# Low halves of the experts' weights computed by GpSimd in three pieces, from scaled weights that ScalarE writes back in place

## The chip, the cores and the metric

The kernel runs on one core of a Trainium2 chip. Its time is the device time of one execution in microseconds (us), as the median of several runs. The engines of the core are TensorE (PE, matmuls), VectorE (DVE), ScalarE (ACT), GpSimd (POOL) and SyncE (SP, which here only issues DMAs). Each engine takes its own instructions strictly in the order of the program; they meet through semaphores.

## The reference

16 sequences of 512 tokens with 256 features pass a gated state-space block and then a mixture of 8 experts, of which each token takes 2:

```python
x = L0_attn_x                                             # (16, 512, 256)
x = x + ssm_block(layernorm(x), W_in, W_out, A_log, B, C, ln_in, ln_out)
x = x + ffn(layernorm(x), w1, w2, router_w)
# ffn, for each token: probs = softmax(x @ router_w.T); the best 2 of 8 experts
h = einsum('td,eid->tei', x, w1)                          # w1 (8, 1024, 256)
y = h[..., 512:] * silu(h[..., :512])
out = einsum('tei,ehi,te->th', y, w2, combine)            # w2 (8, 256, 512)
```

In the block, the input projection gives a state half and a gate half; the state half is clipped and runs through a linear recurrence over the tokens, is multiplied by tanh(gate), projected back, clipped and layer-normalised.

## The kernel before, in words

**Precision.** float32 values enter TensorE as pairs of float16: a high half (the value scaled by a power of two and rounded to float16) and a low half (the scaled value minus the high half). A product is three matmuls: high by high, high by low, low by high. For the experts' weights these halves are made on the chip, once, in the tiles `w1h`, `w1l`, `w2h`, `w2l`, which hold all 8 experts.

**Preparing one expert** e takes these steps. SyncE loads w1 of the expert (128 x 2048 float32) into `stage[(e+1) % 2]` and w2 (128 x 1024) into `stage2[e % 2]`; from expert 2 on it first waits until the low halves of expert e-2 are written, since the buffers are used again. ScalarE squares both with a sum (`weight_squares`, lines 651 and 654; the squares are left for the moment in the place of the low halves), TensorE adds the sums over partitions (`weight_sums`, lines 1319 and 1322, the latter reads the squares in `w1l` and ends with the semaphore `s_unit`), VectorE makes a power-of-two scale out of them (`weight_scale`), ScalarE writes the high halves as a scaled copy to float16 (`weight_high`, lines 660 and 662), and VectorE writes the low halves, `stage * scale - high` in one operation each (`weight_low`, lines 926 and 930). After the last expert VectorE computes `output_bounds`.

**Order.** The whole kernel is a software pipeline written out by hand over a grid of sections, 12 to a step. A table `AT` gives the section of each operation for sequence 0, and the same operation for sequence b stands 12 b sections later. Expert preparation has a table of its own, `WEIGHTS_AT`, with 6 sections from one expert to the next, so each step of 12 sections prepares an even and an odd expert. Sections are not times: they only set the order in which each engine's instructions stand in its queue. Within a section each engine has a fixed order of its own. The expert tiles (71 tiles of 256 rows) start at section 95, after all weights are prepared.

In one step, what matters around the change is this. VectorE takes statistics of the next input (line 827, then `var`, line 838); GpSimd turns the variance into 1/sqrt and the mean's factor (`roots`, three operations of 128 x 4 at lines 586, 587 and 588); ScalarE normalises the input (`xhat`), TensorE transposes and projects it into the two banks `PG`, ScalarE reads these out (`projected`, line 696), VectorE clips (lines 863 and 867), scans (line 875, three operations) and multiplies by the gate (line 882, three), ScalarE and VectorE split the product into halves (lines 703 and 888), TensorE projects back (`unproject`, lines 1253 to 1255), VectorE clips the result in two halves (line 961), takes statistics (`var`, line 969), GpSimd computes the roots of the output, ScalarE normalises `o`, VectorE multiplies by the gain (line 892), adds the residual (line 899), takes statistics again (`var`, line 907), GpSimd computes the roots of the residual, ScalarE normalises the rows into `rbuf` (line 643), TensorE transposes them (line 1267) and computes the router, VectorE picks the experts and their places, and GpSimd scatters the rows to memory with eight indirect DMAs (line 576). GpSimd also issues a DMA that adds the bias to the residual (line 594).

GpSimd's queue in one step, by section within the step: 7 bias, 8 roots of the input and then roots of the output, 9 roots of the residual, 1, 3 and 4 scatters of 3, 3 and 2 DMAs. VectorE's `weight_low` stands at section 6 (even expert, between the first and the second clip of the output) and at section 0 (odd expert, ahead of the scans). ScalarE's `weight_high` stands at section 3 (even) and 9 (odd, between the normalisation of `o` and that of the input).

Of the kernel before, what the change touches and what calls it, by code (L numbers as in the profile page):

```python
# [45 lines left out]
def build(nc, x, w_in_t, w_out_t, a_log, b_in, c_out, g_in, bias_in, g_out, bias_out,  # L46
# [45 lines left out]
        "turn_r_1": 48, "copy_r_1": 49, "router": 49, "logits": 52, "exponentials": 53, "choose": 55,  # L92
        "ranks": 55, "place": 59, "scatter_0": 61, "scatter_1": 63, "scatter_2": 64, "list_tiles": 65,
    }
    WEIGHTS_AT = {"load": 30, "squares": 37, "scale": 39, "low": 42}
    WEIGHTS_EVERY = 6
    TILES_IN_STEP = [0, 0, 0, 2, 4, 4, 4, 4, 4, 3, 4, 3, 5, 4, 3, 5, 4, 4, 14]
    TILES_FROM = 59
# [6 lines left out]
    def due(name, at):  # L105

        b, rest = divmod(at - AT[name], SECTIONS)
        return (b,) if rest == 0 and AHEAD.get(name, 0) <= b < NB else ()

    def weights_due(name, at):  # L110

        e, rest = divmod(at - WEIGHTS_AT[name], WEIGHTS_EVERY)
        return (e,) if rest == 0 and (1 if name == "load" else 0) <= e < E else ()
# [44 lines left out]
    with ExitStack() as ctx:  # L158
# [6 lines left out]
        def sem(name):  # L165
            return ctx.enter_context(nc.semaphore(name))
# [181 lines left out]
        s_w_sum = sem("s_w_sum")  # L348
        s_w_scale = sem("s_w_scale")
        s_w_chain = sem("s_w_chain")  # L350
        s_w1_h = sem("s_w1_h")
        s_w1_l = sem("s_w1_l")
        s_w2_h = sem("s_w2_h")
# [78 lines left out]
        def w1_part(part, e):  # L432
            return part[:, :, bass.ds(e * I2, I2)]

        def w2_part(part, e):
            return part[:, :, bass.ds(e * D, D)]
# [13 lines left out]
        def _(sp):  # L450
# [7 lines left out]
            def load_w1(e):  # L458
                i = (e + 1) % 2
                if e == 1:  # L460
                    sp.wait_ge(s_wi_gain, KD)
                    sp.wait_ge(s_bias_mm, 1)
                if e >= 2:
                    sp.wait_ge(s_w1_l, e - 1)
                sp.dma_start(stage[i][:, :, :], w1_rows[e]).then_inc(s_stage[i], 16)

            def load_w2(e):
# [80 lines left out]
        def _(pool):  # L548
# [41 lines left out]
            def add_bias(b):  # L590
                if b == 0:
# [2 lines left out]
                pool.dma_start(xb[b % NX][:], bout[:].unsqueeze(1).to_broadcast([P, CT, D]),  # L594
                               accum_op=ALU.add).then_inc(s_resb[b % NX], 16)

            def add(j):
                i, n = j % 2, j % TB
                if j in (v[0] for v in PASS_TILES.values()):
                    for b in range(placed_by[j] - NX + 1, placed_by[j] + 1):  # L600
                        if b >= 0:
                            pool.wait_ge(s_out[b % NX], 16 * (b // NX + 1))
                pool.wait_ge(s_yout, j + 1)
                if j >= 1:
                    pool.wait_ge(s_add[1 - i], 16 * NG * ((j - 1) // 2 + 1))
                for g in range(NG):
                    pool.indirect_dma_start(  # L607
                        out=out_rows, out_offset=bass.IndirectOffsetOnAxis(ap=tb_token[n][:, g, :], axis=0),
                        in_=y_out[i][:, g, :], in_offset=None,
                        bounds_check=T - 1, oob_is_err=False, compute_op=ALU.add).then_inc(s_add[i], 16)  # L610

            roots(0, 0, s_a_var, s_a_rstd, s_xhat)

            for at in GRID:
                for b in due("bias", at):
                    add_bias(b)
                for b in due("root_x", at):
                    roots(b, 0, s_a_var, s_a_rstd, s_xhat)
                for b in due("scatter_2", at):
                    scatter(b, 6, 2)  # L620
                for b in due("root_r", at):
                    roots(b, 2, s_r_var, s_r_rstd, s_r)
                for b in due("scatter_1", at):
                    scatter(b, 3, 3)
                for b in due("scatter_0", at):
                    scatter(b, 0, 3)
                for b in due("root_out", at):
                    roots(b, 1, s_c_var, s_c_rstd, s_norm)
                for j, third in thirds(at, 1):
                    if third == 2 and j >= 2:  # L630
                        add(j - 2)
# [7 lines left out]
        def _(act):  # L639
# [17 lines left out]
            def weight_high(e):  # L657
                i, i2 = (e + 1) % 2, e % 2
                act.wait_ge(s_w_scale, e + 1)
                act.activation(w1_part(w1h, e), stage[i][:], ACT.Copy,  # L660
                               scale=w_scale[e % 2][:, 0:1].bitcast(F32)).then_inc(s_w1_h, 1)
                act.activation(w2_part(w2h, e), stage2[i2][:], ACT.Copy,
                               scale=w_scale[e % 2][:, 1:2].bitcast(F32)).then_inc(s_w2_h, 1)

            def normed_x(b):
                if b >= 1:
# [149 lines left out]
        def _(dve):  # L816
# [101 lines left out]
                dve.tensor_scalar(w_scale[e % 2][:], half_exp[:], -float(1 << 23), float(204 << 23),  # L918
                                  ALU.mult, ALU.add).then_inc(s_w_scale, 1)

            def weight_low(e):
                i, i2 = (e + 1) % 2, e % 2
                dve.wait_ge(s_w_scale, e + 1)
                dve.wait_ge(s_unit, e + 1)
                dve.wait_ge(s_w1_h, e + 1)
                dve.scalar_tensor_tensor(out=w1_part(w1l, e), in0=stage[i][:],
                                         scalar=w_scale[e % 2][:, 0:1].bitcast(F32),
                                         in1=w1_part(w1h, e), op0=ALU.mult, op1=ALU.subtract).then_inc(s_w1_l, 1)
                dve.wait_ge(s_w2_h, e + 1)
                dve.scalar_tensor_tensor(out=w2_part(w2l, e), in0=stage2[i2][:],  # L930
                                         scalar=w_scale[e % 2][:, 1:2].bitcast(F32),
                                         in1=w2_part(w2h, e), op0=ALU.mult, op1=ALU.subtract).then_inc(s_w2_l, 1)

            def output_bounds():

                ch = Chain(dve, s_bound_chain)
# [110 lines left out]
            def rows_turned(j):  # L1047
                dve.wait_ge(s_xa[j % XA], 16 * QUADS * (j // XA + 1))
                if j == 0:
                    dve.wait_ge(s_w1_l, E)  # L1050
                else:
                    dve.wait_ge(s_xtl, j)
                dve.transpose(xtf.rearrange("p k (b t) -> p b k t", t=B32), xa[j % XA][:, :, :, :]).then_inc(s_turn, 1)
# [120 lines left out]
            for at in GRID:  # L1174
                for e in weights_due("scale", at):
                    weight_scale(e)
                for e in weights_due("low", at):
                    weight_low(e)
                    if e == E - 1:
                        output_bounds()  # L1180
                for b in due("low_x_0", at):
                    x_low(b, 0)
                for b in due("low_x_1", at):
                    x_low(b, 1)
                for b in due("clip_out_1", at):
                    out_clip(b, 1)
                for b in due("place", at):
                    place(b)
                for b in due("stats_out", at):
                    out_stats(b)  # L1190
                for b in due("gain", at):
                    gain(b)
                for b in due("residual", at):
                    residual(b)
                for b in due("clip_in", at):
                    clip_in(b)
                for b in due("logits", at):
                    logits_less_max(b)
                for b in due("list_tiles", at):
                    if b in PASS_TILES:  # L1200
                        list_tiles(b)
                for b in due("choose", at):
                    choose(b)
                for b in due("stats_r", at):
                    residual_stats(b)
                for b in due("stats_x", at):
                    input_stats(b)
                for b in due("clip_out_0", at):
                    out_clip(b, 0)
                for b in due("clip_gate", at):  # L1210
                    clip_gate(b)
                for b in due("low_z", at):
                    z_low(b)
                for b in due("gated", at):
                    gated(b)
                for b in due("scan", at):
                    scan(b)
                for t in thirds_in.get(at, ()):
                    for j, part in sorted((j, ("turn", "low").index(part)) for part, j in turned_with.get(t, ())):
                        (rows_low if part else rows_turned)(j)  # L1220
                    if t >= 2:
                        tile_third(*divmod(t - 2, 3))
# [4 lines left out]
        def _(pe):  # L1227
# [167 lines left out]
            for at in GRID:  # L1395
# [32 lines left out]
                for j, third in thirds(at, 0):  # L1428
                    if third == 0:
                        if j == 0:  # L1430
                            pe.wait_ge(s_w1_l, E)
                            pe.wait_ge(s_w2_l, E)
                            pe.wait_ge(s_y_inv, 1)
                        pe.wait_ge(s_tiles, listed(j))
                    if third < 2:
                        hidden(j, third, expert(j))
                    elif j >= 1:
                        combined(j - 1, expert(j - 1))
# [36 lines left out]
```

## Time and profile before

| | |
|---|---|
| median of 3 runs | 988.13 us (988.13, 988.31, 984.45) |
| the profiled execution | 984.99 us, span 983.2 us |
| PE busy | 874.7 us (89%) |
| DVE busy | 730.0 us (74%) |
| ACT busy | 575.6 us (59%) |
| POOL busy | 499.2 us (51%) |
| granted TensorE clock, mean | 0.931 of full speed |

The span reaches from the first to the last instruction. Busy time counts only the instructions' own time, without their waits. A granted clock of 1.0 is full speed.

### The profile page before, as it was taken

What the parts mean: (1) busy time and instruction counts of PE and PEld (TensorE: products, weight loads), DVE (VectorE), ACT (ScalarE), POOL (GpSimd) and SP (SyncE); (2) the same over time, 40 slices, a digit from 0 to 9 for tenths busy, and PEclk for the clock granted to TensorE, in tenths of its full rate; (3) what the DMA queues carried; (4) which work ended last, traced back from release to release, by engine and by line L of the source; (5) the groups of instructions that cost most, each with busy time, mean ns of one, the idle gap of its engine ahead of it and who ended that gap; (6) DMA issues with size and microseconds to landing.
All of it is one profiled execution on the core that took longest, in us unless ns stands there. A gap on an engine that the chain in (4) does not pass through costs nothing.

```text
span 983.2 us, 25517 instructions
## 1 busy us (share of the span) xinstructions
PE 874.7 (89%) x7033; PEld 701.8 (71%) x7033; DVE 730.0 (74%) x1866; ACT 575.6 (59%) x963; POOL 499.2 (51%) x454
## 2 busy tenths in 40 slices
PE   4847648569899999999999999999999999999994
PEld 3434525436787887778777887788878888888883
DVE  5778797878979797979788978878776655555551
ACT  4686576446656666675757576755555544455441
POOL 3031653633546574748384756655756534343333
PEclk9858667578999999999999999999999999999997
DMA  7352552433365445644654555445646565434410
GB/s 255 71 175 86 152 188 50 109 81 84 94 94 122 77 108 91 140 81 90 108 117 82 114 97 100 94 77 96 105 89 114 93 137 87 71 58 63 70 21 0
DMA packets 160195, 96.86 MB, mean 99 GB/s; under 512 B 105664, under 2 KB 153664, under 8 KB 160064
## 3 DMA queue, kind: packets, MB, share of 16 engines
q0 software_dynamic: 35040, 42.63, 25.2%
q1 hardware_dynamic: 125024, 52.59, 22.2%
q8 instruction: 69, 1.13, 0.5%
q14 instruction: 62, 0.51, 0.2%
HBM read 41.73 MB, written 46.88 MB: 90 GB/s over the span
## 4 chain that ended last, share of the span: by engine, by line
PE 56%; DVE 20%; ACT 8%; issue 6%; POOL 3%; DVEq 3%; ACTq 1%; DMA 1%; SPq 1%; POOLq 0%
PE HB L1351 9%; PE HB L1354 9%; PE HB L1352 9%; PE HB L1366 4%; PE HB L1368 4%; PE HB L1370 4%; DVE stats L827 3%; PE PM L1276 2%; DVEq L1061 2%; ACT rbuf L643 2%; PE PG L1308 2%; DVE stage L1066 2%; PE PU L1253 2%; PE PG L1309 2%; PE PG L1311 2%
## 5 line engine op out<-in xcount | busy, mean ns | idle before, releaser
L607 POOL DMA_INDIRECT out<-stage,tb x142 | 230.8, 1626 | 170.1 <-ACT stage L736 110.8
L1351 PE MATMUL HB<-stage,w1h 128*128 128x256 f16 x1136 | 281.4, 274 | 5.8 <-issue 2.8
L1352 PE MATMUL HB<-stage,w1h 128*128 128x256 f16 x1136 | 281.3, 274 | 0.0
L1354 PE MATMUL HB<-stage,w1l 128*128 128x256 f16 x1136 | 218.5, 274 | 0.0
L1066 DVE SCALAR_TENSOR_TENSOR stage<-HB,up_scale,stage 128x512 f32<-128x512 f32 x142 | 106.3, 748 | 145.3 <-ACT stage L719 101.9
L586 POOL TENSOR_TENSOR rstd<-var,mhalf 128x4 f32<-128x4 f32 x48 | 65.9, 1373 | 257.3 <-DVE var L907 130.6
L576 POOL DMA_INDIRECT placed_rows<-rbuf,slot x128 | 153.7, 1200 | 41.3 <-issue 36.7
L727 ACT CAST stage<-stage 128x512 f16<-128x512 f32 x142 | 87.4, 615 | 136.7 <-DVE stage L1066 136.7
L719 ACT ACTIVATE stage<-HB,w_inv 128x512 f32<-128x512 f32 x142 | 97.4, 686 | 72.9 <-PE HB L1354 60.7
L1351 PEld LDWEIGHTS HB<-stage,w1h 128*128 x1136 | 111.9, 98 | 28.2 <-issue 11.2
L1352 PEld LDWEIGHTS HB<-stage,w1h 128*128 x1136 | 111.8, 98 | 16.6
L1354 PEld LDWEIGHTS HB<-stage,w1l 128*128 x1136 | 111.9, 98 | 13.7
L1073 DVE TENSOR_TENSOR stage<-stage,stage 128x512 f16<-128x512 f32 x142 | 95.4, 672 | 8.6 <-ACT stage L727 6.1
L1366 PE MATMUL HB<-w2h,stage 128*128 x568 | 86.6, 274 | 4.3 <-DVE stage L1073 3.8
L1368 PE MATMUL HB<-w2h,stage 128*128 x568 | 86.0, 274 | 0.0
L1370 PE MATMUL HB<-w2l,stage 128*128 x568 | 85.6, 274 | 0.0
L1308 PE MATMUL PG<-xT,wih 128*128 128x512 f16 x192 | 79.9, 416 | 4.8 <-DVE xT L955 3.8
L1309 PE MATMUL PG<-xT,wih 128*128 128x512 f16 x192 | 80.2, 418 | 0.0
L696 ACT ACTIVATE xs<-PG,pbias,wi_inv 128x512 f32<-128x512 f32 x48 | 36.2, 775 | 52.5 <-PE PG L1311 52.5
L1366 PEld LDWEIGHTS HB<-w2h,stage 128*128 128x128 f16 x568 | 55.3, 99 | 14.2 <-issue 6.1
L736 ACT ACTIVATE stage<-HB,out_scale 128x256 f32<-128x256 f32 x142 | 59.1, 467 | 7.4 <-PE HB L1370 6.6
L1311 PE MATMUL PG<-xT,wil 128*128 128x512 f16 x192 | 63.3, 414 | 0.0
(195 smaller groups left out, 1573.6 us busy)
## 6 DMA issues: line engine op xcount, KB each, us to landing
xa<-placed_rows SPq DMA_DIRECT2D x284, 64.0 KB
xb<-x SPq DMA_DIRECT2D x16, 512.0 KB, 4.3
stage<-w_t SPq DMA_DIRECT2D x8, 1024.0 KB, 5.0
xb<-bout POOLq DMA_DIRECT2D x16, 512.0 KB, 6.2
out<-xb SPq DMA_DIRECT2D x16, 512.0 KB, 3.0
stage<-w_t SPq DMA_DIRECT2D x8, 512.0 KB, 5.8
placed_rows<-pad_row SPq DMA_DIRECT2D x9, 266.0 KB, 3.9
out<-stage,tb POOLq DMA_INDIRECT x142, 3.9
```

Of the source, the lines that this page charges most:

```text
L576: pool.indirect_dma_start(out=placed, out_offset=bass.IndirectOffsetOnAxis(ap=slot[par][:, k, c:c + 1], axis=0), in_=rbuf[par][:, c, :], i ...
L607: pool.indirect_dma_start(out=out_rows, out_offset=bass.IndirectOffsetOnAxis(ap=tb_token[n][:, g, :], axis=0), in_=y_out[i][:, g, :], in_o ...
L719: act.activation(act_tile[:, cs, :], gate_bank(j, h)[:, :].rearrange("p (k q) -> p k q", k=2), ACT.Silu, scale=w1_inv[:, bass.ds(expert(j) ...
L1066: dve.scalar_tensor_tensor(out=act_tile[:, cs, :], in0=up_bank(j, h)[:, :].rearrange("p (k q) -> p k q", k=2), scalar=up_scale[:, bass.ds( ...
L1308: pe.matmul(bank[:, :], wih[:, k, cols], xT[:, k, :], start=(k == 0), stop=False)
L1309: pe.matmul(bank[:, :], wih[:, k, cols], xT[:, KD + k, :], start=False, stop=False)
L1351: pe.matmul(out_ap, w1h[:, k, cols], xt[i][:, k, :], start=(k == 0), stop=False)
L1352: pe.matmul(out_ap, w1h[:, k, cols], xt[i][:, KD + k, :], start=False, stop=False)
L1354: ins = pe.matmul(out_ap, w1l[:, k, cols], xt[i][:, k, :], start=False, stop=(k == KD - 1))
L1366: pe.matmul(out_ap, yth[i][:, k, rows], w2_part(w2h, e)[:, k, :], start=(k == 0), stop=False)
L1368: pe.matmul(out_ap, ytl[i][:, k, rows], w2_part(w2h, e)[:, k, :], start=False, stop=False)
L1370: ins = pe.matmul(out_ap, yth[i][:, k, rows], w2_part(w2l, e)[:, k, :], start=False, stop=(k == KI - 1))
```

## The change

`weight_high` on ScalarE now first writes the scaled float32 weights back into the staging tiles in place, and then copies them to float16 as the high halves, with a wait for its own write-backs (`s_w_full`) between. The low halves are then a plain subtraction, staging tile minus high half. It moves from VectorE to GpSimd, in three operations of 128 x 1024: each of the two halves (k = 0, 1) of w1, and w2. They stand at sections 42, 43 and 44 of the table, and in each section ahead of GpSimd's other work. The semaphore `s_w1_l` now counts two for each expert.

```diff
-    WEIGHTS_AT = {"load": 30, "squares": 37, "scale": 39, "low": 42}
+    WEIGHTS_AT = {"load": 30, "squares": 37, "scale": 39, "low": 42, "low_0": 42, "low_1": 43,
+                  "low_2": 44}
...
                 if e >= 2:
-                    sp.wait_ge(s_w1_l, e - 1)
+                    sp.wait_ge(s_w1_l, KD * (e - 1))
...
+            def weight_low(e, k):
+                i = (e + 1) % 2
+                pool.wait_ge(s_unit, e + 1)
+                pool.wait_ge(s_w1_h, e + 1)
+                pool.tensor_tensor(w1_part(w1l, e)[:, k, :], stage[i][:, k, :], w1_part(w1h, e)[:, k, :],
+                                   ALU.subtract).then_inc(s_w1_l, 1)
+
+            def weight2_low(e):
+                pool.wait_ge(s_w2_h, e + 1)
+                pool.tensor_tensor(w2_part(w2l, e), stage2[e % 2][:], w2_part(w2h, e), ALU.subtract).then_inc(s_w2_l, 1)
...
             for at in GRID:
+                for k in range(KD):
+                    for e in weights_due(f"low_{k}", at):
+                        weight_low(e, k)
+                for e in weights_due("low_2", at):
+                    weight2_low(e)
                 for b in due("bias", at):
...
                 act.wait_ge(s_w_scale, e + 1)
-                act.activation(w1_part(w1h, e), stage[i][:], ACT.Copy,
-                               scale=w_scale[e % 2][:, 0:1].bitcast(F32)).then_inc(s_w1_h, 1)
-                act.activation(w2_part(w2h, e), stage2[i2][:], ACT.Copy,
-                               scale=w_scale[e % 2][:, 1:2].bitcast(F32)).then_inc(s_w2_h, 1)
+                act.activation(stage[i][:], stage[i][:], ACT.Copy,
+                               scale=w_scale[e % 2][:, 0:1].bitcast(F32)).then_inc(s_w_full, 1)
+                act.activation(stage2[i2][:], stage2[i2][:], ACT.Copy,
+                               scale=w_scale[e % 2][:, 1:2].bitcast(F32)).then_inc(s_w_full, 1)
+                act.wait_ge(s_w_full, 2 * e + 1)
+                act.copy(w1_part(w1h, e), stage[i][:]).then_inc(s_w1_h, 1)
+                act.wait_ge(s_w_full, 2 * e + 2)
+                act.copy(w2_part(w2h, e), stage2[i2][:]).then_inc(s_w2_h, 1)
...
             for at in GRID:
                 for e in weights_due("scale", at):
                     weight_scale(e)
-                for e in weights_due("low", at):
-                    weight_low(e)
-                    if e == E - 1:
-                        output_bounds()
+                if weights_due("low", at) == (E - 1,):
+                    output_bounds()
```

VectorE's `weight_low` is removed, and the waits of VectorE and TensorE for all low halves count `KD * E`.

## Rows read from the trace of the kernel before

**Rows 1.** Windows: engines' busy us (instructions), granted clock, DMA share, GB/s.
```profile
core 0: us, PE busy (x) PEld busy (x) DVE busy (x) ACT busy (x) POOL busy (x), PEclk, DMA share, GB/s
90.00:120.00 30.00, 18.14 (x108) 12.02 (x105) 23.77 (x57) 21.09 (x29) 18.44 (x16) 0.66 0.47 143
...
840.00:940.00 100.00, 100.00 (x919) 89.63 (x917) 53.18 (x90) 48.99 (x90) 40.06 (x26) 1.00 0.42 61
```

**Rows 2.** Chain of waits, 62 to 104 us: start, length, engine, tile, line.
```profile
97.86 2.34 POOL mr L587
...
100.28 2.20 POOL nmr L588
```

**Rows 3.** GpSimd's timeline, 30 to 215 us: start, length, operation [idle before <-releaser].
```profile
50.40 1.64 POOL L586 TENSOR_TENSOR rstd<-var,mhalf 128x4 f32<-128x4 f32 x1 [7.28 <-DVE var L969]
...
88.46 1.01 POOL L586 TENSOR_TENSOR rstd<-var,mhalf 128x4 f32<-128x4 f32 x1 [8.59 <-DVE var L969]
...
89.82 0.20 POOL L588 TENSOR_TENSOR nmr<-mr,minus 128x4 f32<-128x4 f32 x1
96.78 1.01 POOL L586 TENSOR_TENSOR rstd<-var,mhalf 128x4 f32<-128x4 f32 x1 [6.76 <-DVE var L907]
...
114.81 1.41 POOL L594 DMA_DIRECT2D xb<-bout  x1
116.93 1.04 POOL L586 TENSOR_TENSOR rstd<-var,mhalf 128x4 f32<-128x4 f32 x1 [0.71 <-DVE var L838]
...
126.56 1.01 POOL L586 TENSOR_TENSOR rstd<-var,mhalf 128x4 f32<-128x4 f32 x1 [8.03 <-DVE var L969]
...
166.09 1.01 POOL L586 TENSOR_TENSOR rstd<-var,mhalf 128x4 f32<-128x4 f32 x1 [9.41 <-DVE var L969]
```

**Rows 4.** VectorE's timeline, 62 to 216 us.
```profile
85.45 0.81 DVE L961 TENSOR_SCALAR o<-PU,o_top,o_bottom 128x512 f32<-128x512 f32 x1
...
97.81 2.35 DVE L926 SCALAR_TENSOR_TENSOR w1l<-stage,w_scale,w1h 128x2048 f16<-128x2048 f32 x1
100.07 1.28 DVE L930 SCALAR_TENSOR_TENSOR w2l<-stage,w_scale,w2h 128x1024 f16<-128x1024 f32 x1
101.26 3.45 DVE L875 TENSOR_TENSOR_SCAN xs<-dec,xs 128x512 f32<-128x512 f32 x3
105.34 0.96 DVE L867 TENSOR_SCALAR gate<-gate 128x1536 f32<-128x1536 f32 x1 [0.62 <-ACT gate L696]
...
143.50 1.16 DVE L867 TENSOR_SCALAR gate<-gate 128x1536 f32<-128x1536 f32 x1 [0.65 <-ACT gate L696]
```

**Rows 5.** TensorE's timeline: the last matmul of the output projection.
```profile
84.14 0.27 PE L1255 MATMUL PU<-woh,zpair 128*128 128x256 f16 x1
```

**Rows 6.** ScalarE's timeline, 28 to 216 us.
```profile
37.77 2.00 ACT L660 ACTIVATE w1h<-stage,w_scale 128x2048 f16<-128x2048 f32 x1
39.67 1.13 ACT L662 ACTIVATE w2h<-stage,w_scale 128x1024 f16<-128x1024 f32 x1
...
72.05 1.50 ACT L703 CAST zpair<-gate 128x1536 f16<-128x1536 f32 x1
73.42 2.03 ACT L660 ACTIVATE w1h<-stage,w_scale 128x2048 f16<-128x2048 f32 x1
...
102.57 2.07 ACT L643 ACTIVATE rbuf<-xb,nmr,rstd 128x256 f32<-128x256 f32 x4 [4.21 <-POOL nmr L588]
...
106.33 1.91 ACT L651 ACTIVATE w1l<-stage 128x2048 bf16<-128x2048 f32 x1
...
178.07 2.07 ACT L643 ACTIVATE rbuf<-xb,nmr,rstd 128x256 f32<-128x256 f32 x4 [2.08 <-POOL nmr L588]
```

**Rows 7.** Groups of GpSimd's instructions, 0 to 260 us: busy us, mean ns.
```profile
L558 POOL TENSOR_SCALAR_AFFINE_SELECT ident<-ident 128x128 f32<-128x128 f32 x1 | 0.3, 284 | 0.3 <-POOL shift L555 0.3
...
L551 POOL MEMSET ident<- 128x128 f32 x1 | 0.2, 204 | 0.3 <-POOLq L1466 0.3
...
L562 POOL MEMSET pad_row<- 128x1 int32 x1 | 0.1, 88 | 0.0
```

**Rows 8.** SyncE's timeline: a load of an expert's weights is issued.
```profile
84.36 0.37 SPq L465 DMA_DIRECT2D stage<-w_t  x1
```

More of the change, by code:

```diff
@@ L350, in build @@
         s_w_chain = sem("s_w_chain")
+        s_w_full = sem("s_w_full")
         s_w1_h = sem("s_w1_h")
@@ L919, in weight_scale @@
                                   ALU.mult, ALU.add).then_inc(s_w_scale, 1)
[L921 to L932, printed above, removed]
             def output_bounds():
@@ L1049, in rows_turned @@
                 if j == 0:
-                    dve.wait_ge(s_w1_l, E)
+                    dve.wait_ge(s_w1_l, KD * E)
                 else:
@@ L1430, in _ @@
                         if j == 0:
-                            pe.wait_ge(s_w1_l, E)
+                            pe.wait_ge(s_w1_l, KD * E)
                             pe.wait_ge(s_w2_l, E)
```

## The prediction, on record before the result

> **What bounds the kernel now.** I read the windows first. From about 240 us to the end TensorE is busy all but a few per cent of the time (100 us of the 100 from 840 on), and it takes its work in order; before that it is not the bound: from 90 to 120 us it works 18.1 us of 30, at a granted clock of 0.66, VectorE 23.8, ScalarE 21.1, GpSimd 18.4 [rows 1]. All weight preparation lies in the early stretch (about 32 to 180 us). TensorE's later work is a fixed amount behind it, so whatever the early stretch wins or loses should arrive at the end in full. The early stretch is a ring of short dependent steps; the chain of waits runs through all engines, and twice per ring through GpSimd's little root operations, the ones that turn a variance into 1/sqrt [rows 2]. I call them root_x, root_out and root_r. One ring handles one sequence and two experts, one even and one odd. I measure it between starts of root_out: 50.40, 88.46, 126.56, 166.09, so 38.1, 38.1 and 39.5 us [rows 3].
>
> **What the change removes.** VectorE loses 2.35 + 1.28 = 3.6 us per expert [rows 4]. For the even expert this stood between the two clips of the output projection. The second clip began at 85.45 [rows 4]; its last matmul began at 84.14 and took 0.27 [rows 5], so it could have begun at about 84.5. Only 1.0 of the 3.6 us is on the path; TensorE is late next. For the odd expert the two subtractions run right beside root_r: its second and third operations, of 0.20 us when undisturbed [rows 3], took 2.34 and 2.20 us and ended as the VectorE operations beside them ended (97.81 + 2.35 = 100.16 and 97.86 + 2.34 = 100.20 for the first pair; the second outlasted the w2 subtraction and ended with the first scan) [rows 2, 4]. Without the subtractions the scans, 1.15 us each (3.45 for three), move up to the same place [rows 4], so I price root_r at 1.0 + 1.2 + 1.2 + gaps = 3.5 us against 5.7.
>
> **What it adds on ScalarE.** The two scaled writes stay (2.00 and 1.13 us) [rows 6] and two copies come behind them. A cast of 128x1536 takes 1.50, so 2.0 us for 128x2048 and 1.0 for 128x1024: 3.0 us per expert [rows 6]. The write-backs are finished over 1 us before the copies wait for them, so the new waits cost nothing. For odd experts this falls into a gap: ScalarE waited 4.21 us for root_r before it normalised the rows at 102.57 [rows 6]. The copies eat 3.0 of that; the rows can start 1.2 us earlier and no more, though GpSimd would allow 2.2. For even experts it falls into ScalarE's gaps between projected banks, which TensorE hides by having two banks. In the ring of the last expert the gap was 2.08 us [rows 6], so there the copies cost 0.9 us.
>
> **What it adds on GpSimd.** Three subtractions of 128x1024 per expert (two for w1, one for w2), six per ring. The trace has no two-input operation of this size. Rows for the price: a memset of one column 0.088, of 128 columns 0.204, so 0.9 ns a column for a write; a select of 128 columns, one read and one write, 0.284, so 1.5 ns [rows 7]. Lower end: write alone, 1.0 us for a piece. A second read added at the same 0.6 ns gives 2.15 ns a column, 2.3 us. Upper end: both reads in passes of their own, 3.1 ns, 3.2 us. I take 2.3, the extrapolation of operand by operand, which makes 13.8 us per ring. The Trainium skill (GPSIMD Engine Reference, 3.1 Elementwise) gives 4,497 ns for a tensor_tensor of 2048 fp32 columns; by it a piece would be 2.25 us and the sum the same within 1 us per ring.
>
> **Where these stand in GpSimd's queue** decides the case. The odd expert's pieces come right after root_r, between and ahead of the scatters. The even expert's pieces stand at sections 6, 7 and 8 of the ring, ahead of root_x and root_out. GpSimd runs in order, so root_out waits for everything. The cycle of GpSimd's queue, from row differences: root_out to the start of root_r 96.78 - 88.46 = 8.3 (it idles there, as ScalarE and VectorE work in between; nothing can fill it, for the pieces stand behind) [rows 3]; root_r 3.5; scatters and bias, from 102.5 to 116.93 less 0.7 idle, 13.7 [rows 2, 3]; root_x 1.6 (as 88.46 to 90.02) [rows 3]; six pieces 13.8. That is 40.9. Pieces started while VectorE reads two SBUF operands wait as root_r's did; I allow one scan, 1.2 us, per ring: 42.1 us. The queue had 8 us of idle time before root_out [rows 3] and that is more than used up. The path through VectorE and ScalarE would by itself take 38.1 - 1.2 - 1.0 = 35.9, so it has 6 us to spare, and moderate delays there are hidden.
>
> **The sum.** First ring: w1's high half is ready at 37.77 + 2.0 + 1.13 + 2.0 = 42.9 [rows 6]; then three pieces (6.9), a bias DMA issue (1.4) and root_x (1.6) stand ahead of root_out: 52.8 instead of 50.40, +2.4 [rows 3]. Next: no scatters yet, but ScalarE starts the even expert at 73.42 + 2.4 [rows 6], the half is ready 5.1 us later, then the same 9.9 us: root_out at 90.9 instead of 88.46, +2.4. Then two full cycles of 42.1: 133.0 (before 126.56, +6.4) and 175.1 (before 166.09, +9.0). Last expert: no even expert follows, so no queue ahead of root_out; ScalarE +0.9, and about 1 us of scans held back by a piece. Total +10.9 us. The profiled execution took 984.99 us (span 983.2): 995.9. Two of the three runs shown are 3 us above that execution, the third is below it; I add one for that: 997.
>
> **SP's queue.** The loads of expert e wait for the low half of e-2, now on GpSimd, and stores and x loads stand behind them. Expert 4's load was issued at 84.36 [rows 8] and its squares began at 106.33 [rows 6]: 22 us for a load; a delay of 5 to 9 us is covered. If pieces cost 3.2 us it is still covered, barely in the last two.
>
> **VectorE held by GpSimd.** One row shows this side: the gate clip took 1.16 instead of 0.96 us with a scatter running beside it [rows 4]. What a 2.3 us piece does to a scan that arrives behind it no row shows: from 0 to 2.3 us for each meeting. The Trainium skill (SBUF — State Buffer, Who interferes with whom) says that a VectorE instruction with two SBUF inputs contends with a GpSimd one that reads SBUF, and in a 2-port mode the one that issues first holds the shared pair for its whole instruction. The trace agrees for GpSimd as the loser (0.20 becoming 2.34). By the rule scan, gate clip, products and gate subtraction each may be held up to 2.3 us. In my forecast the 6 us to spare hide most of this; in the rivals it counts.
>
> **Rivals.**
> 1. Cheap pieces, faster. If a piece costs 1.0 us (the lower end), GpSimd's cycle is 42.1 - 7.8 = 34.3, below the 35.9 of the other path. Then root_out gains 1.0 in the first ring, 1.0 in the second, 2.2 less about 0.7 of held VectorE in each full one, and loses 0.9 in the last: -4 us, 981. The point at which it turns: the cycle without pieces is 28.3, so 38.1 leaves 9.8 for six pieces, 1.6 us each. For it: half of the GpSimd time in the stretch is idle and VectorE is the busiest [rows 1]. Against it: the select row already gives 1.6 us with a single read.
> 2. No difference. Pieces near 1.6 us, or the full rings lose what the first ones gain: within 5 us, 985 to 989.
> 3. Dear pieces, or VectorE held on the path. At 3.2 us a full cycle is 42.1 + 5.4 = 47.5, the first ring loses 2.7 more and the last also: 10.9 + 2.7 + 10.8 + 1 = +25, 1010. With pieces at 2.3 but held scans beyond the spare 6 us, about +14 to +18, 1001. Against the first: it needs the two reads not to overlap at all.
>
> **How the numbers follow.** GpSimd's queue as the bound with pieces of about 2 to 2.6 us: 0.52; its own range 991 to 1001 (each 0.1 us of a piece moves the sum by about 1.8 us). Rival 1: 0.20. Rival 2: 0.16. Rival 3: 0.12. Half a per cent, 5 us, is about what a measurement of this kernel can tell, its own runs spreading over 4. Slower by over 0.5% gets 0.52 + 0.12 = 0.64, same 0.16, faster 0.20. The range has to reach part of rival 1 and the lower half of rival 3: 981 to 1008.
>
> **What would show it.** Right: a piece of about 2.3 us; in front of the root_out operations GpSimd idles near 0 instead of 8 us, and they start about 42 us apart; VectorE waits for ScalarE's output normalisation before the gain, by several us; ScalarE's gap before the rows' normalisation shrinks from 4.2 to about 1; second clip right behind its matmul; TensorE from 250 us on the same, shifted. Wrong: GpSimd still idle by some us before root_out (pieces cheap), or root_out waiting for VectorE with long scans, products and subtractions (the held port), or a shift at 204 us that is gone at the end.

## The result

The changed kernel takes 992.61 us (median of 4 runs, 991.96 to 996.72) against 986.36 us (median of 4 runs of the kernel before, the three that the forecast had seen and one more, 984.45 to 988.31): a ratio of 1.0078, 95% interval 1.006 to 1.0097. It is slower by 0.8%. The 997 us of the forecast lie 4.4 us above this, and its range was 981 to 1008. The predicted loss of 10.9 us compares with 6.3 us between the medians. The profiled execution was the slowest of the four, 996.72 us (span 994.7), and that is a loss of 11.7 us against the profiled one of before. The end of this section takes up the difference between 6.3 and 11.7.

First the view on which the forecast rested, GpSimd's timeline of the changed kernel, one ring from root_out to root_out. Its numbers answer to [rows 3]. L588 to L590 are the roots, L603 the two w1 pieces (merged, so the length is of both), L608 the w2 piece.

```profile
89.82 1.01 POOL L588 TENSOR_TENSOR rstd<-var,mhalf 128x4 f32<-128x4 f32 x1
...
91.18 0.95 POOL L590 TENSOR_TENSOR nmr<-mr,minus 128x4 f32<-128x4 f32 x1
98.89 1.01 POOL L588 TENSOR_TENSOR rstd<-var,mhalf 128x4 f32<-128x4 f32 x1 [6.76 <-DVE var L929]
...
101.20 1.04 POOL L590 TENSOR_TENSOR nmr<-mr,minus 128x4 f32<-128x4 f32 x1
102.20 5.18 POOL L603 TENSOR_TENSOR w1l<-stage,w1h 128x1024 f16<-128x1024 f32 x2
...
111.81 2.13 POOL L608 TENSOR_TENSOR w2l<-stage,w2h 128x1024 f16<-128x1024 f32 x1
...
120.62 4.21 POOL L603 TENSOR_TENSOR w1l<-stage,w1h 128x1024 f16<-128x1024 f32 x2
124.77 1.41 POOL L596 DMA_DIRECT2D xb<-bout  x1
125.66 2.69 POOL L608 TENSOR_TENSOR w2l<-stage,w2h 128x1024 f16<-128x1024 f32 x1
127.74 1.61 POOL L588 TENSOR_TENSOR rstd<-var,mhalf 128x4 f32<-128x4 f32 x1
...
129.85 1.81 POOL L588 TENSOR_TENSOR rstd<-var,mhalf 128x4 f32<-128x4 f32 x1
...
169.98 1.82 POOL L588 TENSOR_TENSOR rstd<-var,mhalf 128x4 f32<-128x4 f32 x1
...
211.34 1.01 POOL L588 TENSOR_TENSOR rstd<-var,mhalf 128x4 f32<-128x4 f32 x1 [5.78 <-DVE var L978]
```

The reader should see three things. From 98.89 to 131 us GpSimd has no gap but 0.2 to 0.3 us at the scatters: the 8.03 us of idle time that stood before root_out at 126.56 are gone [rows 3]. The rings are 129.85 - 89.82 = 40.0 and 169.98 - 129.85 = 40.1 us, against 38.1 and 39.5. And the last one, to 211.34, is 41.4 us, though nothing of an even expert is in it; in the kernel before the same ring, from 166.09 to 203.62, was 37.5 us. A piece alone takes 2.1 us (two in 4.21); 5.18 us is two pieces behind a scan.

Two rows of the kernel before, for comparison: a short step of the output bounds in VectorE's timeline, and the root_out that ends the last ring in GpSimd's.

```profile
183.05 0.17 DVE L945 TENSOR_SCALAR row_exp<-unit_max 128x8 int32<-128x8 int32 x1
...
203.62 1.01 POOL L586 TENSOR_TENSOR rstd<-var,mhalf 128x4 f32<-128x4 f32 x1 [5.74 <-DVE var L969]
```

VectorE's and ScalarE's timelines of the changed kernel follow. VectorE's first two rows are the second clip and the gate clip, at the places that the forecast named; behind them stand three short operations that were not slow in the kernel before. The second view is ScalarE's.

```profile
85.89 0.81 DVE L970 TENSOR_SCALAR o<-PU,o_top,o_bottom 128x512 f32<-128x512 f32 x1 [2.38 <-PE PU L1262]
...
105.88 2.32 DVE L889 TENSOR_SCALAR gate<-gate 128x1536 f32<-128x1536 f32 x1 [2.51 <-ACT gate L718]
...
111.81 2.17 DVE L936 TENSOR_SCALAR half_exp<-square_sum 128x2 int32<-128x2 int32 x1
...
125.94 2.44 DVE L978 TENSOR_SCALAR var<-mv,o_eps 128x4 f32<-128x4 f32 x1
...
188.32 2.52 DVE L954 TENSOR_SCALAR row_exp<-unit_max 128x8 int32<-128x8 int32 x1
```

```profile
103.11 2.07 ACT L661 ACTIVATE rbuf<-xb,nmr,rstd 128x256 f32<-128x256 f32 x4
...
132.27 2.07 ACT L661 ACTIVATE o<-o,nmr,rstd 128x256 f32<-128x256 f32 x4 [4.03 <-POOL nmr L590]
...
183.35 2.07 ACT L661 ACTIVATE rbuf<-xb,nmr,rstd 128x256 f32<-128x256 f32 x4
```

The gate clip takes 2.32 us instead of 0.96 [rows 4]. An operation on 128x2 numbers takes 2.17 us; it starts with the piece at 111.81 and ends with it at 113.94. The one at 188.32 takes 2.52 us instead of 0.17; it stands in the output bounds, which come ahead of the scans and are on the path of the last ring. The variance at 125.94 takes 2.44 us and is ready at 128.38, but root_out starts only at 129.85, behind root_x: the queue is the later of the two, by 1.5 us. The normalisation of the rows at 103.11 no longer waits at all, where it waited 4.21 us before [rows 6]: ScalarE is now the late one there. The normalisation of `o` waits 4.03 us for root_out.

From root_out at 211.34, 7.7 us late, to the end, another 3.8 us are lost in this one execution. Windows show a part of it, first of the kernel before, then of the changed one (columns as in [rows 1]).

```profile
250.00:255.00 5.00, 2.71 (x26) 2.30 (x24) 4.23 (x15) 3.60 (x7) 2.81 (x5) 1.00 0.13 36
255.00:260.00 5.00, 4.71 (x44) 4.05 (x43) 4.92 (x6) 3.46 (x8) 2.90 (x3) 1.00 0.56 162
```

```profile
240.00:245.00 5.00, 2.26 (x17) 1.47 (x16) 4.75 (x16) 4.26 (x7) 1.76 (x3) 0.97 0.12 18
245.00:250.00 5.00, 5.00 (x28) 3.09 (x27) 3.58 (x15) 1.39 (x2) 0.55 (x1) 0.69 0.01 2
...
260.00:265.00 5.00, 2.42 (x21) 1.77 (x19) 4.83 (x15) 4.93 (x10) 2.75 (x3) 1.00 0.12 35
265.00:270.00 5.00, 5.00 (x33) 3.98 (x32) 4.88 (x7) 1.78 (x5) 2.90 (x3) 0.66 0.51 155
```

In the changed kernel TensorE was busy 2.26 and 2.42 of 5 us in two windows, and in the window behind each of them the granted clock was 0.69 and 0.66, so most of it at 1.2 GHz instead of 2.4, while TensorE was busy throughout. In the kernel before its emptiest window of this stretch has 2.71 us, and the one behind it kept 1.00. At full clock the same work would have taken 0.69 and 0.66 of the 5 us, so 1.6 + 1.7 = 3.3 us are lost there. Not all of it arrives. GpSimd's timelines, of the kernel before and of the changed one, have the same roots of a later sequence at these times:

```profile
298.73 1.41 POOL L586 TENSOR_TENSOR rstd<-var,mhalf 128x4 f32<-128x4 f32 x1 [10.82 <-DVE var L907]
```

```profile
308.99 1.41 POOL L588 TENSOR_TENSOR rstd<-var,mhalf 128x4 f32<-128x4 f32 x1 [10.88 <-DVE var L929]
```

They are 10.3 us late, so about 2.5 of the 3.8 us are lost by then; where the other 1.2 us come from is not shown. The three other runs of the changed kernel took 991.96 to 993.1 us, 7.0 to 8.1 us above the profiled execution of before, about what the 7.7 us alone would give. Whether they kept the clock at these two places is open: only one execution is profiled, and their mean granted clocks, 0.929, 0.929 and 0.925, are not clearly above its 0.928.

### The profile page after: what moved, and what is told of

Its sections match the earlier page's. It is cut to its first block, busy times and chain, and to the rows that moved or that the text cites. A ratio compares the mean times of both kernels' runs of the same rounds, so it can differ in the third digit from the quotient of the medians.

```text
span 994.7 us, 25549 instructions
## 1 busy us (share of the span) xinstructions
PE 876.9 (88%) x7033; PEld 700.3 (70%) x7033; DVE 718.8 (72%) x1850; ACT 597.2 (60%) x979; POOL 546.4 (55%) x478
## 4 chain that ended last, share of the span: by engine, by line
PE 53%; DVE 15%; ACT 10%; POOL 8%; issue 6%; DVEq 3%; ACTq 1%; DMA 1%; SPq 1%; POOLq 0%
PE HB L1358 9%; PE HB L1359 9%; PE HB L1361 9%; PE HB L1373 5%; PE HB L1377 4%; PE HB L1375 4%; DVE stats L849 2%; DVEq L1070 2%; POOL w1l L603 2%; POOL rstd L588 2%; DVE stage L1075 2%; POOL placed_rows L578 2%; ACT rbuf L661 2%; PE PG L1315 2%; PE PM L1283 2%
## 5 line engine op out<-in xcount | busy, mean ns | idle before, releaser
L588 POOL TENSOR_TENSOR rstd<-var,mhalf 128x4 f32<-128x4 f32 x48 | 68.8, 1434 | 190.7 <-DVE var L929 127.0
L1361 PEld LDWEIGHTS HB<-stage,w1l 128*128 x1136 | 111.7, 98 | 13.4
L1373 PEld LDWEIGHTS HB<-w2h,stage 128*128 128x128 f16 x568 | 55.4, 99 | 15.8 <-issue 7.5
L1375 PEld LDWEIGHTS HB<-w2h,stage 128*128 128x128 f16 x568 | 55.9, 98 | 6.6
```

The source lines that it names most:

```text
L1361: ins = pe.matmul(out_ap, w1l[:, k, cols], xt[i][:, k, :], start=False, stop=(k == KD - 1))
L1373: pe.matmul(out_ap, yth[i][:, k, rows], w2_part(w2h, e)[:, k, :], start=(k == 0), stop=False)
L1375: pe.matmul(out_ap, ytl[i][:, k, rows], w2_part(w2h, e)[:, k, :], start=False, stop=False)
```

## Experiments

Every kernel was timed against the kernel before on the same chip; the ratios have their 95% intervals. "Ring" is the time between starts of root_out in the profiled execution, as in the forecast; the kernel before has 38.1, 38.1, 39.5 and 37.5, the last three of them from 88.46 on. "The port" is short for what the forecast calls the held port: VectorE or GpSimd waits while an instruction of the other runs. In the expected texts theory Q puts the loss on GpSimd's full queue and theory P on VectorE held in this way.

**1. Pieces cut to 4 columns.** What the change would be worth if GpSimd's work cost nothing: all but 4 columns of each piece is left out, so most of the low halves is not computed. The w2 piece is cut in the same way.

```diff
-                pool.tensor_tensor(w1_part(w1l, e)[:, k, :], stage[i][:, k, :], w1_part(w1h, e)[:, k, :],
+                pool.tensor_tensor(w1_part(w1l, e)[:, k, 0:4], stage[i][:, k, 0:4], w1_part(w1h, e)[:, k, 0:4],
                                    ALU.subtract).then_inc(s_w1_l, 1)
```

> The changed kernel with GpSimd's pieces cut to the first 4 columns each, so most of the low halves is not computed; queue places, waits and ScalarE's copies stay. Theory Q (the pieces fill GpSimd's queue ahead of the output's roots) and theory P (the pieces hold VectorE's instructions) both say that all of the loss goes: the ring shrinks from 40.1 us to about 36, and the time comes out 4 to 6 us below the kernel before, near 981. If ScalarE's copies cost something on the path after all (rival), it stays at or above the kernel before, 986 or more.

Measured: 980.86 us (5 runs), ratio 0.995 (0.9937 to 0.9963). The rings from 88.10 on were 35.7, 36.6 and 38.2 us. So the path through VectorE and ScalarE does shorten as forecast (35.9), ScalarE's copies are no obstacle in full rings, and all of the loss, about 12 us from kernel to kernel, hangs on the length of GpSimd's pieces. It does not tell whether by the queue or by the port.

**2. ScalarE's part alone.** VectorE does a plain subtraction on the written-back weights; GpSimd does nothing.

```diff
+                    dve.tensor_tensor(w1_part(w1l, e), stage[i][:], w1_part(w1h, e),
+                                      ALU.subtract).then_inc(s_w1_l[e % 2], KD)
```

> ScalarE's part of the change alone: write-backs and copies as in the change, but VectorE does the subtraction (as a plain one, at its old place), GpSimd nothing. If ScalarE's gaps cover the copies, as the prediction has it: 0 to 2 us above the kernel before, 987. If 3 us for each expert land on the path: 986 + 24 = 1010; if only the odd ones: 998.

Measured: 984.11 us (12 runs), ratio 0.9983 (0.9971 to 0.9995), 2 us below the kernel before rather than 0 to 2 above; the three rings from 87.38 on are all about 37.5 us. The copies are hidden; and something was gained that no theory had. The second and third operation of root_r show it, in GpSimd's timeline of this kernel:

```profile
96.80 2.28 POOL L590 TENSOR_TENSOR mr<-mv,rstd 128x4 f32<-128x4 f32 x1
99.15 1.06 POOL L591 TENSOR_TENSOR nmr<-mr,minus 128x4 f32<-128x4 f32 x1
```

Behind a plain subtraction the third root operation takes 1.06 us; behind `scalar_tensor_tensor` it took 2.20, missing the end of the w2 subtraction and waiting for the first scan too [rows 2]. Why GpSimd gets in between in the one case and not in the other was not tested.

**3. Even experts back on VectorE,** odd ones as in the change; and **4.** the reverse. An expert's parity chooses between the old code and the new; the semaphores of the low halves are kept apart by parity.

```diff
+    LOW_BY = ('dve_before', 'pool')
...
                     for e in weights_due(f"low_{k}", at):
-                        weight_low(e, k)
+                        if LOW_BY[e % 2] == "pool":
+                            weight_low(e, k)
```

> Even experts prepared as before (high by one scaled copy, low by VectorE), odd experts as in the change. GpSimd's queue then has 6.3 us less per ring and nothing of it ahead of the output's roots. Theory Q: the ring falls to about 37 us (38.1 before, less 1.2 for the odd expert), the last ring keeps its 2 to 3 us of loss, so 983 to 986. Theory P (the odd expert's pieces hold the gate clip and the products of VectorE, and these are on the path): 988 to 991.

> The other half: even experts on GpSimd with ScalarE's write-backs, odd experts as before. If the even pieces' place ahead of the two roots costs by itself (theory E), the output's roots come late in each ring from the second on, ring about 39.5, time 991. If only the sum of both experts' pieces overfills GpSimd's queue (theory Q), the queue has 8 us of idle time for 6.3 us of pieces, the ring stays at 37.5 to 38.3 and the time at 986 to 988.

Measured: odd experts on GpSimd 987.47 us (12 runs), ratio 1.0006 (0.9994 to 1.0017); even experts on GpSimd 986.13 us (12 runs), ratio 0.9998 (0.9986 to 1.0009). Either half alone costs nothing that can be measured, both together 6 us. Rings with the odd ones on GpSimd: from 88.29 on 37.4, 37.5 and 40.5; with the even ones: from 88.86 on 38.1, 38.0 and 37.3. Root_out in GpSimd's timeline, with the odd experts' pieces and then with the even ones':

```profile
125.68 1.01 POOL L589 TENSOR_TENSOR rstd<-var,mhalf 128x4 f32<-128x4 f32 x1 [2.58 <-DVE var L1010]
```

```profile
126.98 1.01 POOL L589 TENSOR_TENSOR rstd<-var,mhalf 128x4 f32<-128x4 f32 x1
```

With the odd ones GpSimd still idles 2.58 us before root_out; with the even ones it comes straight from root_x, 0.3 us after its variance is ready (126.46 + 0.23). So the place of the even pieces ahead of the roots does not cost by itself; their sum with the odd pieces does. With half of the pieces the queue has room, and with all of them it has not. Experiment 3 came out above the 983 to 986 of theory Q: it was 2.9 us ahead at the root_out of 163.15 (before 166.09), and its last ring, 40.5 instead of 37.5 us, gave all of it back. The two theories are not told apart by its time alone, which lies between their ranges; it is the idle 2.58 us and the ring of 37.4 us that speak for the queue. The next experiment takes the last ring up.

**5. Only expert 7 back on VectorE,** experts 0 to 6 as in the change.

```diff
+    LOW_BY = ('pool', 'pool', 'pool', 'pool', 'pool', 'pool', 'pool', 'dve_before')
```

> The changed kernel, but expert 7's low halves by VectorE as before (its high halves by one scaled copy); experts 0 to 6 on GpSimd. In the changed kernel a 0.17 us step of the output bounds took 2.52 us beside expert 7's w2 piece, on the path. If that hold and ScalarE's copies are the loss of the last ring, the ring from 170 us on falls from 41.4 to about 38.3 and the time from 992.6 to 989.5. Rival: the ring stays long because it begins late and TensorE is what waits (clock, projection): 992.

Measured: 990.10 us (12 runs), ratio 1.0037 (1.0024 to 1.005); the last ring went from 169.50 to 207.39, 37.9 us instead of 41.4. So about 3.5 us of the loss were expert 7 alone (2.5 us by the medians, 4 us by the ratios): its copies, and its w2 piece holding the step of the output bounds seen at 188.32. This run does not tell the two apart, but the rows do. The held step is 2.52 - 0.17 = 2.35 us. The normalisation of the rows starts 13.4 us after root_out (183.35 - 169.98) instead of 12.0 [rows 3, 6], 1.4 us later; 0.8 of it is root_out's own first operation (1.82 us instead of 1.01), which leaves 0.6 us for ScalarE's copies. 2.35 + 1.4 us is nearly all of the 3.8 us by which the last ring grew.

**6. Odd experts 1, 3 and 5 only.**

> As even_back, but expert 7 by VectorE as before too, so only experts 1, 3 and 5 go to GpSimd. even_back was level with the kernel before although its rings of 37.4 us were shorter, because its last ring took 40.5 us. If that ring's loss is expert 7's copies and its piece beside the output bounds, it falls to 37.5 and the time to 984. If not, 987. The reordering of VectorE alone (980) should stay ahead, since ScalarE's copies hold back the odd experts' rows here.

Measured: 983.77 us (12 runs), ratio 0.9979 (0.997 to 0.9989). The last ring is 201.93 - 164.59 = 37.3 us. As expected, and this is the part of the change that is worth something: 0.2%, with an interval that ends just below 1.

**7. The even experts' pieces in GpSimd's idle time** between root_out and root_r, the odd experts' between the scatters.

```diff
-    WEIGHTS_AT = {"load": 30, "squares": 37, "scale": 39, "low": 42, "low_0": 42, "low_1": 43,
-                  "low_2": 44}
+    WEIGHTS_AT = {"load": 30, "squares": 37, "scale": 39, "low": 42, "low_0": 45, "low_1": 45,
+                  "low_2": 45}
```

> All three pieces moved to one section between the output's roots and the residual's roots (section 45 of the table, even expert; 51, between scatters, odd expert). GpSimd idles 6.76 us there in each ring and the pieces take 6.3. Theory Q alone: they fit, nothing stands ahead of the output's roots any more but the odd expert's, the ring falls to about 36.5 and the time to 980 to 984. Theory P: the gain and the residual addition, both with two SBUF inputs and both on the path, are held for up to 2.1 us each, the residual's roots come 2 to 4 us later in each ring, and the time is 988 to 996.

Measured: 1005.71 us (5 runs), ratio 1.0196 (1.0183 to 1.021). Worse than the worst expectation, and it shows what the port can cost. GpSimd's timeline of this kernel first, then VectorE's:

```profile
90.54 1.01 POOL L588 TENSOR_TENSOR rstd<-var,mhalf 128x4 f32<-128x4 f32 x1 [8.16 <-DVE var L978]
...
92.06 4.21 POOL L603 TENSOR_TENSOR w1l<-stage,w1h 128x1024 f16<-128x1024 f32 x2
96.22 2.13 POOL L608 TENSOR_TENSOR w2l<-stage,w2h 128x1024 f16<-128x1024 f32 x1
104.55 1.01 POOL L588 TENSOR_TENSOR rstd<-var,mhalf 128x4 f32<-128x4 f32 x1 [6.21 <-DVE var L929]
...
112.97 4.21 POOL L603 TENSOR_TENSOR w1l<-stage,w1h 128x1024 f16<-128x1024 f32 x2
117.13 2.12 POOL L608 TENSOR_TENSOR w2l<-stage,w2h 128x1024 f16<-128x1024 f32 x1
```

```profile
98.53 0.95 DVE L885 TENSOR_SCALAR xs<-xs 128x1536 f32<-128x1536 f32 x1
...
112.14 8.33 DVE L904 SCALAR_TENSOR_TENSOR gate<-xs,w_z,gate 128x512 f32<-128x512 f32 x3
```

The row at 112.14 merges three products. The shortest, median and longest in ns of two comparisons of 128x32, just ahead of the clip, and then of these products:

```profile
L1000 DVE TENSOR_TENSOR hot<-iota,top_f x2: 2066/2110/2155, 94.2 to 96.2; 128x32 f32<-128x32 f32 x2
```

```profile
L904 DVE SCALAR_TENSOR_TENSOR gate<-xs,w_z,gate x3: 740/750/6998, 112.1 to 119.7; 128x512 f32<-128x512 f32 x3
```

The pieces themselves run unhindered, 2.1 us each, and VectorE gets almost nothing done until the last of them ends, at 98.35 and at 119.25, but in two ways. The comparisons of 128x32, on the even expert's row, take 2.07 and 2.16 us: each waits for one piece and gets through behind it. Of the three products, on the odd expert's row, two take 0.74 and 0.75 us and one takes 7.00: that one waited for all three pieces, 6.25 us. So root_r starts 14.0 us after root_out instead of 8.3 [rows 3], and the rings are 42.4 and 43.4 us (next root_out at 132.94 and 176.31).

**8. The same with pieces of 128 columns,** 24 for an expert instead of 3.

```diff
+                for q in range(8):
+                    cs = slice(q * P, (q + 1) * P)
+                    ins = pool.tensor_tensor(w1_part(w1l, e)[:, k, cs], stage[i][:, k, cs], w1_part(w1h, e)[:, k, cs],
+                                             ALU.subtract)
+                ins.then_inc(s_w1_l, 1)
```

> As in_gap, but each GpSimd piece of 1024 columns cut into eight of 128 that follow one another, 24 for an expert instead of 3. In in_gap VectorE's instructions stood still for the whole row of three pieces (a clip of 0.95 us began 6 us late, three products took 8.33 instead of 2.08). Theory H (the port stays with GpSimd as long as its queue has a next instruction ready): VectorE still stands still for the whole row, now a little longer (24 x 0.3 us = 7 us), time 1006 to 1015. Theory S (the port is given up between instructions): VectorE slips in after each 0.3 us, loses about 1 us per ring, and the time falls to 985 to 992.

Measured: 1014.45 us (4 runs), ratio 1.0288 (1.027 to 1.0305). The time is in theory H's range, but the rows show both behaviours. VectorE's timeline:

```profile
94.79 1.24 DVE L893 TENSOR_SCALAR xs<-xs 128x1536 f32<-128x1536 f32 x1
...
96.70 1.46 DVE L922 TENSOR_TENSOR o<-o,gout 128x1024 f32<-128x1024 f32 x1
98.19 1.33 DVE L929 TENSOR_TENSOR xb<-o,xb 128x1024 f32<-128x1024 f32 x1
...
112.47 11.28 DVE L912 SCALAR_TENSOR_TENSOR gate<-xs,w_z,gate 128x512 f32<-128x512 f32 x3
```

One of these three products took 9.94 us:

```profile
L912 DVE SCALAR_TENSOR_TENSOR gate<-xs,w_z,gate x3: 740/751/9944, 112.5 to 123.0; 128x512 f32<-128x512 f32 x3
```

GpSimd's timeline:

```profile
93.24 8.88 POOL L605 TENSOR_TENSOR w1l<-stage,w1h 128x128 f16<-128x128 f32 x16
102.08 4.03 POOL L614 TENSOR_TENSOR w2l<-stage,w2h 128x128 f16<-128x128 f32 x8
106.08 1.92 POOL L588 TENSOR_TENSOR rstd<-var,mhalf 128x4 f32<-128x4 f32 x1
...
113.28 6.18 POOL L605 TENSOR_TENSOR w1l<-stage,w1h 128x128 f16<-128x128 f32 x16
119.42 3.10 POOL L614 TENSOR_TENSOR w2l<-stage,w2h 128x128 f16<-128x128 f32 x8
```

From 94 to 103 us VectorE slips in between the small pieces and loses only 0.1 to 0.3 us an instruction, as theory S has it; there GpSimd is the one held (12.9 us for the row instead of 9.3) and the row outlasts its gap, so root_r starts 4.3 us after its variance is there (101.76), late by the queue. From 113 us on one product stands for the whole row of 24 pieces, 11.28 - 2.08 = 9.2 us, as theory H has it. The instructions that slip in, here and in experiment 7, are tensor_scalar and tensor_tensor, the one that does not is a scalar_tensor_tensor; whether that decides it was not tested and stays open.

**9. and 10. The gain without GpSimd.** Experiments 2 and 7 suggest that the collisions at the port are worth moving. So the kernel before, with VectorE's queue alone reordered: low halves of experts 1, 3 and 5 behind the scans instead of ahead of them.

```diff
                 for b in due("scan", at):
                     scan(b)
+                for e in weights_due("low", at):
+                    if e % 2 and e < E - 1:
+                        weight_low(e)
```

> The kernel before with one reordering of VectorE's queue: the low halves of experts 1, 3 and 5 come behind the three scans instead of ahead of them; GpSimd and ScalarE unchanged. If the residual's roots are slow because they share the port with VectorE's long instructions, each now collides with a 1.15 us scan instead of a 2.35 us subtraction: 3.5 instead of 5.7 us, and VectorE's 3.6 us fall into its wait for the gate bank. Ring 36 us, time 980 to 982. If VectorE's moved work comes on the path instead (gate products late): 986 or more.

And with the even experts' low halves ahead of the first output clip too:

```diff
+                for e in weights_due("low", at + 2):
+                    if e % 2 == 0:
+                        weight_low(e)
                 for b in due("clip_out_0", at):
                     out_clip(b, 0)
```

> As odd_after_scan, and the even experts' low halves moved from between the two output clips to ahead of the first, where VectorE idles 2.5 to 3.9 us for TensorE. Worth 1.0 us per ring less what the first clip is late: 976 to 980 if VectorE's idle time covers it, no better than odd_after_scan if the first clip's delay of up to 1 us passes on through TensorE.

Measured: 979.96 us (6 runs), ratio 0.9933 (0.9914 to 0.9953), and 978.55 us (6 runs), ratio 0.9916 (0.99 to 0.9932). The first has rings of 35.5, 36.6 and 37.2 us from 88.23 on. Its GpSimd timeline, and behind it VectorE's:

```profile
96.55 1.01 POOL L586 TENSOR_TENSOR rstd<-var,mhalf 128x4 f32<-128x4 f32 x1 [6.76 <-DVE var L907]
97.63 1.15 POOL L587 TENSOR_TENSOR mr<-mv,rstd 128x4 f32<-128x4 f32 x1
98.86 1.03 POOL L588 TENSOR_TENSOR nmr<-mr,minus 128x4 f32<-128x4 f32 x1
```

```profile
97.58 3.44 DVE L875 TENSOR_TENSOR_SCAN xs<-dec,xs 128x512 f32<-128x512 f32 x3
101.20 2.35 DVE L926 SCALAR_TENSOR_TENSOR w1l<-stage,w_scale,w1h 128x2048 f16<-128x2048 f32 x1 [0.18 <-issue]
```

The roots take 3.35 us instead of 5.7, and VectorE's subtraction stands in the time that it spent waiting; how much each of the two gives was not separated. This beats the kernel before and the changed one. Between the two reorderings the intervals overlap; the second step's 1.4 us is not shown by the ratios.

## Why the prediction was right, and where its sum was not

**The bound.** Right. GpSimd's queue became the bound in full rings. The cut pieces give 35.7 us for the other path (forecast 35.9), the uncut ones 40.0, and either half of the pieces alone costs nothing. Of the predicted signs these are in the trace: no idle time before root_out in the full rings, VectorE's second clip behind its matmul, and VectorE waiting for ScalarE's normalisation of `o`, though by about 2 us where several were forecast. The rings are 40 us and not 42, ScalarE's gap before the rows is gone instead of about 1 us, and TensorE's work from 250 us on is not the same, shifted, in the profiled execution. The queue's cycle also holds waits of GpSimd beside VectorE, 2.3 us outside root_r (5.18 us for 4.21, 1.61 for 1.03, 0.95 for 0.20), so queue and port are not wholly separate causes; the forecast had allowed 1.2 us for them.

**Removed work.** Right: the second clip now waits for TensorE, and root_r takes 3.35 us (forecast 3.5, before 5.7).

**ScalarE's copies.** Right in price (1.88 and 1.04 us, forecast 2.0 and 1.0) and place: the rows' normalisation follows ScalarE's own work without a wait, and experiment 2 loses nothing. The forecast contradicted itself here: a normalisation that starts as soon as ScalarE is free has no gap before it, and yet a gap of about 1 us stood among the signs.

**The piece.** 2.1 us, extrapolated to 2.3. Over six pieces that is 1.2 us too much per ring.

**The cycle, 42.1 forecast and 40.0 measured, is the mis-sized term.** Pieces with their waits 13.6 (5.2 + 2.1 + 4.2 + 2.1) instead of 15.0. Scatters with the bias 11.9 instead of 13.7. I carried them over with the lengths that they had in the kernel before, where the first four ran beside VectorE's scans, clip and products and took 1.88, 1.59, 1.20 and 1.02 us; in the changed kernel the w1 pieces stand in that place and the scatters come later. All eight now take 8.9 us instead of 10.0; that this is the reason was not tested. And the w2 piece starts 0.9 us after the bias DMA, whose full 1.4 us I had counted. Against this, root_out to root_r took 9.1 instead of 8.3, since root_out itself met the clip of VectorE (its last step 0.95 us for 0.20), and root_x 2.1 instead of 1.6. Over two rings the forecast had +6.6 us where +2.5 came (1.4 late at 89.82, 3.9 late at 169.98).

**The first rings.** +2.4 and +2.4 forecast, +2.9 and +1.4 measured; half a microsecond of the first is already there at ScalarE's first write (38.24 instead of 37.77).

**The last ring.** +1.9 forecast, +3.8 measured. I had 0.9 us for ScalarE and VectorE's scans held for about 1 us; measured were 1.4 us until the rows' normalisation, 0.8 of them in root_out, and what was held was no scan but a 0.17 us step of the output bounds, for 2.35 us. The rule of the Trainium skill on the shared port that I weighed (SBUF — State Buffer, Who interferes with whom) holds in this direction too: in experiment 7 the comparisons, with two SBUF inputs, took 2.07 and 2.16 us, so VectorE was the loser for one GpSimd piece each time. The product of 7.00 us waited for three, which is more than the one whole instruction of that rule; there the measurement decides. My mistake was in looking for it at long instructions only.

**The whole.** The errors partly cancelled: 9.0 us late after the full rings by the forecast, 3.9 measured; 10.9 at the end of the weights, 7.7 measured. That the profiled execution nevertheless lost 11.7 us comes from the 3.8 us behind the last ring, in part the granted clock, for which the forecast had no term; that it is near 10.9 is luck. The medians' 6.3 us is 57% of the forecast. The direction was not luck, since it hung on the full queue, but the size was forecast too large in the cycle and too small in the last ring.

## What to carry to other kernels

Before giving work to a half-idle engine, write down its queue in one cycle: busy time plus the idle time that no instruction can be moved into. Here GpSimd was 51% busy and still had room for only half of the six pieces, because 6.8 us of its idle time lies between two of its own steps on the path, and work placed in just that gap held VectorE back until it was done. When two engines show odd durations beside each other (0.20 us becoming 2.34), reordering one queue so that they no longer meet can be worth more than moving the work: it gave 0.7% here with no added instruction.

## What the runs showed of the hardware that I had not expected

Cutting GpSimd's work into pieces does not by itself let VectorE in. Three pieces in a row held one of VectorE's products for 6.25 us, the whole row, and 24 small ones held one for 9.2 us; yet the same small ones let a clip and two tensor_tensor instructions through with 0.1 to 0.3 us each, and between the three large ones two comparisons got through, one behind each piece. Even an operation on 128x2 numbers waits (0.17 us became 2.17), and it can stand on the path. And in the other direction, GpSimd's third root operation got in behind a plain subtraction (1.06 us) where behind a scalar_tensor_tensor it waited for one instruction more (2.20 us).
